# A sixteen-sublayer network on eight cores: another order of the two samples' stages, and unread matmuls at other places

**Profiler page.** The page is one execution under the profiler, slowest core; times in us unless marked ns, Lnnn a source line. Parts: engine busy times, 40 slices in busy tenths (PEclk is TensorE's granted clock), DMA queues, the critical chain, the costliest instruction groups (busy, mean ns, idle before and its releaser), DMA issues.

```text
span 973.4 us, 13492 instructions; the slowest of 8 cores (955.4 to 973.4 us)
## 1 busy us (share of the span) xinstructions
PE 764.3 (79%) x5020; PEld 511.1 (53%) x5020; DVE 589.8 (61%) x1439; ACT 398.0 (41%) x891; POOL 220.6 (23%) x280
## 2 busy tenths in 40 slices
PE   5000389998996769999998898789888987798987
PEld 3000365665565545665676555554564456456776
DVE  4999866454657877677237555654645347736653
ACT  1300035455465425664344453155413332564332
POOL 3445564123400415134000000000000120012121
PEclk8555688688798959998599999799986699799999
DMA  7940000000000000000010000110011001100000
GB/s 201 300 135 0 0 1 1 1 1 1 0 2 0 1 0 1 1 2 0 1 34 12 24 1 2 34 35 2 2 33 34 2 1 33 35 3 0 2 1 11
DMA packets 18769, 23.08 MB, mean 24 GB/s; under 512 B 4496, under 2 KB 15504, under 8 KB 18448
## 3 DMA queue, kind: packets, MB, share of 16 engines
q1 hardware_dynamic: 18704, 22.23, 7.8%
HBM read 15.47 MB, written 0.26 MB: 16 GB/s over the span
## 4 chain that ended last, share of the span: by engine, by line
PE 45%; DVE 33%; POOL 5%; ACT 5%; SPq 5%; issue 4%; DMA 2%; DVEq 1%; POOLq 0%; ACTq 0%
PE psum L1299 6%; PE psum L475 5%; SPq L955 4%; DVE maxima L1157 4%; PE psum L1371 2%; PE psum L502 2%; PE psum L483 2%; POOL rstd L430 2%; PE psum L1085 2%; PE psum L1060 2%; PE psum L1333 2%; DVE arena L678 2%; PE psum L1303 2%; DMA qk<-arena 2%; PE psum L1269 1%
## 5 line engine op out<-in xcount | busy, mean ns | idle before, releaser
L475 PE MATMUL psum<-L0a_wqkv,ident 128*128 128x192 f32 x766 | 177.3, 372 | 5.8 <-DMA L0a_wqkv<-in_L0a_wqkv 5.8
L475 PEld LDWEIGHTS psum<-L0a_wqkv,ident 128*128 128x128 f32 x766 | 142.1, 215 | 30.4 <-issue 29.4
L429 POOL TENSOR_SCALAR rstd<-mv 128x2 f32<-128x2 f32 (+3 forms) x56 | 12.2, 217 | 564.6 <-DVE mv L416 323.8
L1157 DVE TENSOR_REDUCE maxima<-psum 128x4 f32<-128x1024 f32 (+1 forms) x64 | 72.0, 1151 | 59.0 <-PE psum L1035 58.5
L926 ACT ACTIVATE arena<-psum 128x512 f32<-128x512 f32 (+1 forms) x128 | 69.5, 570 | 60.1 <-PE psum L1085 59.8
L483 PE MATMUL psum<-ident,tok 128*128 128x128 f32 x52 | 12.2, 322 | 96.7 <-DVE tok L656 84.5
L1299 PE MATMUL psum<-arena 64*128 64x128 f32 (+1 forms) x256 | 63.9, 379 | 0.9 <-ACT arena L1428 0.7
L1442 ACT ACTIVATE arena<-psum,maxima 128x128 f32<-128x128 f32 (+1 forms) x128 | 49.2, 391 | 36.6 <-DVE maxima L1510 35.9
L483 PEld LDWEIGHTS psum<-ident,tok 128*128 128x128 f32 x52 | 6.5, 155 | 104.4 <-DVE tok L656 85.5
L430 POOL TENSOR_TENSOR rstd<-rstd,minus_half 128x2 f32<-128x2 f32 (+3 forms) x58 | 56.6, 975 | 4.8
L1470 POOL TENSOR_TENSOR arena<-arena,minus_half 128x8 f32<-128x8 f32 x32 | 54.1, 1691 | 2.7
(11 more groups left out here) (423 smaller groups left out, 1689.7 us busy)
## 6 DMA issues: line engine op xcount, KB each, us to landing
qk<-arena SPq DMA_DIRECT2D x96, 64.0 KB
L1f_w<-in_L1f_w SPq DMA_DIRECT2D x2, 2048.0 KB, 15.5
L0f_wqkv<-in_L0f_wqkv SPq DMA_DIRECT2D x2, 768.0 KB, 8.2
L3b_dec<-in_L3b_dec SPq DMA_DIRECT2D x1, 768.0 KB, 8.7
L0f_w<-in_L0f_w SPq DMA_DIRECT2D x2, 341.0 KB, 8.7
L0a_w<-in_L0a_w SPq DMA_DIRECT2D x2, 256.0 KB, 5.6
L0f_wo<-in_L0f_wo SPq DMA_DIRECT2D x2, 256.0 KB, 8.5
L2f_w<-in_L2f_w SPq DMA_DIRECT2D x2, 256.0 KB, 9.2
```

The source lines that it names most:

```text
L475: pe.matmul(bank(s, quiet[s], 192, 320), w["ident"][:], w["L0a_wqkv"][:, 0:192], start=True, stop=True, skip_group_check=True)
L1157: dve.tensor_reduce(maxima[s][:, at:at + 4].rearrange("p (i h) -> p h i", h=2), psum[s][:, first * BANK:(first + 2) * BANK].rearrange("p ( ...
```

**Old kernel.**

| what | value |
|---|---|
| time, median of 3 runs | 981.15 us (971.06 to 987.91) |
| the profiled execution: its time, and the span of its slowest core | 975.15 us, 973.4 us |
| spans of the 8 cores | 955.4 to 973.4 us |
| mean granted TensorE clock, slowest core and fastest core | 0.854 and 0.875 |
| busy on the slowest core: TensorE matmuls, VectorE, ScalarE, GpSimd | 764.3, 589.8, 398.0, 220.6 us |

**Computes.**

```python
x = x + _L0_attn_a_ref(_layernorm(x), ...)   # differential attention, 16 heads, and an MLP
x = x + _L0_ffn_ref(_layernorm(x), ...)      # two layers of local attention and a gated MLP
x = x + _L0_attn_b_ref(_layernorm(x), ...)   # RWKV scan over the tokens
x = x + _L0_ffn_ref(_layernorm(x), ...)      # the same two local layers
x = x + _L1_attn_a_ref(_layernorm(x), ...)   # attention, 16 heads of 8
x = x + _L1_ffn_ref(_layernorm(x), ...)      # 8 experts
x = x + _L1_attn_b_ref(_layernorm(x), ...)   # attention, 16 heads of 8, with biases
x = x + _L1_ffn_ref(_layernorm(x), ...)
x = x + _L2_attn_a_ref(_layernorm(x), ...)   # causal differential attention
x = x + _L2_ffn_ref(_layernorm(x), ...)      # MLP with ternary weights
x = x + _L2_attn_b_ref(_layernorm(x), ...)   # grouped attention with rotary positions
x = x + _L2_ffn_ref(_layernorm(x), ...)
x = x + _L3_attn_a_ref(_layernorm(x), ...)   # convolution, linear scan, gated MLP
x = x + _L3_ffn_ref(_layernorm(x), ...)      # MLP with ternary weights
x = x + _L3_attn_b_ref(_layernorm(x), ...)   # retention
x = x + _L3_ffn_ref(_layernorm(x), ...)

def _layer(x, wqkv, qs, ksc, wo, lg, lb, w1, b1, w2, b2):   # a local layer of _L0_ffn_ref
    q, k, v = jnp.split(shift_token(x) @ wqkv, 3, axis=-1)
    ...
    q, k = rotary_xpos(l2norm(q) * qs, l2norm(k) * ksc)
    x = x + local_attention(q, k, v) @ wo
    ...
    a, g = jnp.split(h @ w1 + b1, 2, axis=-1)
    return x + (a * jax.nn.gelu(g, approximate=False)) @ w2 + b2
```

**Change tried.** For every engine the string of `TURNS` is another permutation of the same digits: 230 of TensorE's 736 places hold the other sample's number, 262 of VectorE's 732, 226 of ScalarE's 640, 10 of GpSimd's 152 and 2 of SyncE's 40. `WARM` names other stages and counts: 202 unread matmuls ahead of stages of sample 0 (176 before) and 222 ahead of stages of sample 1 (207 before), 424 in all (383 before). No stage's instructions are changed, and each sample's stages keep their order. The diff, cut:

```diff
 TURNS = {
     "gpsimd":
-        "01001100010101010100110110100000000111111111000000000111111111001010000000001111"
+        "01001011000101100100110110100000010011111111000000000111111111001010000000001111"
...
     "tensor":
-        "00110000001110010000100100010010110011011000010101000101100001101011100110101000"
-        "11110001110100100101011011100110001010110010011010010010101110101101110110101111"
+        "00110000001110001010010000110100101000100110010101010010010001010111010100110100"
+        "01110110110101000101011010101010011010101010101001010010101110101011101110110111"
...
     "sync":
-        "0000111011000011101100010110110001011011",
+        "0000111011000011101100011010110001011011",
 }
...
 WARM = (
-    {0: 6, 3: 5, 4: 5, 8: 1, 11: 2, 21: 2, 44: 1, 62: 1, 66: 1, 67: 1, 83: 1, 85: 4, 86: 2, 87: 1, 88: 4,
-     107: 4, 117: 1, 124: 1, 134: 2, 140: 2, 143: 2, 152: 1, 153: 1, 155: 1, 158: 1, 159: 3, 160: 1,
-     174: 5, 176: 5, 179: 3, 182: 3, 187: 1, 188: 3, 191: 1, 192: 1, 194: 3, 195: 1, 196: 1, 215: 6,
-     228: 6, 230: 1, 231: 1, 232: 8, 235: 4, 237: 4, 239: 2, 242: 1, 249: 1, 250: 1, 251: 1, 271: 9,
-     284: 8, 294: 2, 299: 2, 303: 2, 312: 1, 335: 1, 340: 1, 347: 2, 349: 3, 355: 2, 356: 1, 357: 2,
-     358: 2, 364: 4, 366: 13, 367: 1},
-    {0: 3, 1: 3, 4: 3, 6: 1, 8: 1, 26: 1, 34: 1, 38: 1, 39: 1, 40: 1, 63: 6, 73: 2, 76: 3, 77: 3, 79: 2,
-     81: 3, 82: 3, 83: 3, 84: 3, 85: 1, 100: 1, 107: 1, 111: 1, 117: 1, 122: 1, 133: 2, 147: 1, 151: 4,
-     152: 9, 154: 4, 157: 5, 158: 1, 159: 7, 172: 1, 174: 1, 178: 2, 189: 4, 192: 1, 193: 1, 196: 3,
-     213: 5, 230: 1, 236: 1, 242: 1, 245: 1, 248: 1, 249: 5, 252: 2, 269: 3, 270: 2, 288: 1, 301: 2,
-     302: 9, 305: 8, 307: 13, 309: 5, 310: 1, 311: 7, 331: 1, 332: 1, 336: 1, 337: 2, 340: 1, 343: 1,
-     344: 3, 345: 5, 350: 13, 356: 3, 358: 1, 359: 1, 366: 8, 367: 2},
+    {0: 8, 2: 5, 3: 9, 4: 5, 7: 3, 8: 1, 9: 1, 11: 2, 21: 1, 30: 4, 44: 1, 59: 1, 66: 3, 67: 1, 80: 1,
+     83: 1, 85: 4, 86: 3, 88: 2, 107: 4, 117: 1, 123: 2, 134: 2, 139: 1, 144: 8, 152: 1, 153: 1, 156: 1,
+     157: 1, 160: 2, 171: 1, 172: 3, 173: 1, 174: 7, 176: 3, 177: 1, 179: 1, 182: 4, 187: 1, 188: 3,
+     194: 3, 196: 1, 213: 5, 214: 1, 215: 3, 228: 5, 230: 1, 235: 4, 237: 2, 238: 2, 239: 2, 244: 1,
+     250: 1, 269: 4, 271: 2, 284: 8, 294: 2, 299: 1, 303: 1, 305: 2, 307: 1, 308: 2, 311: 2, 327: 1,
+     331: 1, 339: 1, 348: 1, 349: 1, 350: 2, 352: 4, 354: 3, 363: 3, 364: 7, 366: 13, 367: 4},
+    {0: 1, 1: 2, 4: 3, 7: 3, 26: 2, 34: 2, 38: 1, 39: 2, 40: 2, 63: 6, 77: 5, 78: 1, 79: 3, 80: 2, 81: 3,
+     82: 2, 83: 3, 84: 3, 85: 1, 100: 1, 117: 3, 120: 3, 133: 2, 140: 2, 147: 5, 151: 4, 152: 6, 154: 4,
+     157: 5, 159: 5, 172: 1, 177: 1, 179: 2, 189: 4, 193: 1, 196: 4, 213: 8, 235: 1, 238: 2, 239: 3,
+     242: 1, 249: 5, 269: 3, 288: 1, 298: 1, 299: 2, 302: 8, 303: 1, 305: 5, 306: 3, 307: 14, 309: 4,
+     311: 7, 331: 1, 334: 4, 336: 2, 340: 1, 342: 2, 343: 2, 345: 5, 350: 15, 354: 3, 356: 5, 363: 2,
+     366: 10, 367: 1},
 )
```

More of the change, by code:

```diff
@@ L87 @@
     "gpsimd":
-        "01001100010101010100110110100000000111111111000000000111111111001010000000001111"
-        "111111000000000111111111000111010011010011000101011100010101010110100111",
+        "01001011000101100100110110100000010011111111000000000111111111001010000000001111"
+        "111111000000000111111111000111010011010011000101101100010101010110100111",
     "scalar":
-        "00110011010001001000100000010101001011010001011000101010101111011011010011010101"
-        "00000101011010001101001101100010101011011111001111011010100111001010010010000000"
@@ L93 @@
[L93 to L98, removed]
@@ L99 @@
-    "tensor":
-        "00110000001110010000100100010010110011011000010101000101100001101011100110101000"
-        "11110001110100100101011011100110001010110010011010010010101110101101110110101111"
[L102 to L108, removed]
+        "00110101010001000110000010001010100010101100100110010010101111010110110101010100"
@@ new lines @@
+        "01000101011001010010101010110100101011011110101111011010100111001010001100000000"
+        "00100101011010001010110111011101101101011010100010100100101000101010011001101011"
+        "01011011011101101110100101000011010100110010001000110111001000000011001100101011"
+        "10111011111101111011100101000110111011000010110101000100111110100101000000000011"
+        "00001001110101011011111101111101110101010001010110110010001100111011010101100100"
+        "01000000000100010011000010111111111011110111011011100010010101100010011100101001"
@@ new lines @@
+        "10010000000111000100001001101111011110101110111110111100100101100110101100110111",
+    "tensor":
+        "00110000001110001010010000110100101000100110010101010010010001010111010100110100"
+        "01110110110101000101011010101010011010101010101001010010101110101011101110110111"
+        "11010100101000000000100100001011011001010010101001110010101110101010101010110001"
+        "11001011100010100101010110101001101010100110101010101110101011100111111101001000"
+        "10100101000000000101010010111001001101010101101101110010111011011011000010011100"
+        "01010101101110110011111111110010010000000000000001010101011101010110011010110101"
+        "01011110101011101011100011001100100100110001110101011111111100100100000000001001"
+        "00101011010010010101001010101111111101011101101110011010111010010010000000011000"
+        "01101010010100110001010101100110101111010111011011101110110010100110011010101011"
@@ L109 @@
         "0011010101101111",
     "vector":
[L111 to L120, removed]
+        "00110100100110001011101000100001101110110001001001011100000011001110101000110001"
+        "10100101110011101010111000000010110101000111001011100100111110011011100001010001"
@@ new lines @@
+        "00101001011100100110010011000101010010110010100011111000110111011011011011011010"
+        "00100001110000100100011101010101101111101101101101000100100101010000100111010110"
+        "01001011000100110101010101001001011010010110101101010110101011110110101111100110"
+        "10010111010000010010010001110100011101101110011000011000010101101001110011110110"
+        "11011010010101011001010101011101000101001000010011001011100011110100010110000110"
+        "01001101000111011111101100101101001101101000101001000111011001011110000000011111"
@@ L121 @@
+        "00010010101001001110101111000110110110010011000101101011101001110101100111000110"
+        "101111010111",
     "sync":
-        "0000111011000011101100010110110001011011",
+        "0000111011000011101100011010110001011011",
 }
 WARM = (
[12 rows of a table removed]
[12 rows of a table added]
 )
```

**Predicted.** The prediction took TensorE, 45% of the chain of waits, and its clock as the limit. From 981 us it added 9 for unread matmuls, took off 23 for the clock and nothing for the order: 967 us, range 938 to 994.

**Outcome.** The edit saved 4.4% of the run time.

The change makes the kernel faster: 925.38 us, median of 4 runs (924.86 to 1007.46), against 976.11 us for the kernel before in the same session (965.55 to 987.91); the ratio is 0.9555, 95% interval 0.949 to 0.962. In some runs of several kernels the cores of one die have a lower clock than the others and the time is longer; ratios leave those runs out, which keeps the 1007 us out here and leaves a single run of one experiment (the new order with the old unread matmuls).

A forecast was written before the change was run, and what follows sets the result against it.

The forecast's parts named there:

- the starting point: Time of the kernel before from which the forecast counted: 981 us.
- nothing net from the order itself: Whole kernel: the new order of stages was put at no net gain, though fewer waits between samples were thought possible.
- The clock's term: TensorE at the lower clock: a little over half of 41 us was expected back, 23 us.
- five stretches of 20 us: Windows with TensorE busy but clock averaging 0.50 to 0.65: 82 us at the lower level, at most 41 us to regain.
- The price used: Where TensorE is the limit, each microsecond at the lower clock holds work taking half at the higher level.
- The mechanism behind that term: On TensorE, the change could end some idle gaps after which the clock falls; this underlay the 23 us.
- The added unread work: On TensorE, 41 more unread matmuls at 0.231 us per instruction: 19 us of work, about 9 us on the path.
- The way to a slower kernel: Stages put too early, two new gaps with clock falls, nothing recovered: 1024 us; chance 0.13 for slower by over 2%.

**Why the prediction was wrong.**

The forecast was 967 us, 938 to 994, with an even chance of a change within 2%. The kernel took 925.4 us: the direction was right, the size was not, and the time lies below the range. About 5 us of the miss are the starting point, 981 us where the kernel before took 976.1 over all four runs. The rest lies in the terms. On core 0, the slowest in both profiles, the span fell by 49.7 us: the matmuls that are read took 38.2 us less, the time in which TensorE has no matmul fell by 19.6 us, and unread matmuls took 8.0 us more.

**The main cause is the new order, with unread matmuls in place.** With the new order and the old unread matmuls the median core took 925.1 us, against 961.2 before and 919.6 with the whole change; with the old order and the new unread matmuls the ratio to before was 0.9988. The kernel's own time, that of its slowest core, fell from 976.1 to 948.5 us by the order alone, and to 925.4 only with the new unread matmuls as well. The change pays in two ways. On a core near the middle the time in which TensorE has no matmul falls by 19.7 us, and the matmuls that are read take 30.7 us less, since 86.6 us instead of 153.8 are spent at 1.2 GHz; 11.1 us more of unread matmuls stand against that.

**The step that failed: "nothing net from the order itself".** The forecast put the waits of one sample's stage behind the other's at zero, without a row or a reason for it. The whole change takes 19.7 us off the time without a matmul on the middle core, and the order with the old unread matmuls 9.3 us. With no unread matmuls at all the time without a matmul was 191.3 us in the new order and 209.5 in the old on the median of the eight cores, a saving of 18.2 us by the order alone.

**The clock's term was too small.** It was put at 23 us, a little over half of what five stretches of 20 us could give. The trace gives 30.7 us on a middle core and 38.2 on core 0, the slowest (581.5 to 543.3 us of read work). One of the five, at 750 to 770 us, is a fall that only two of the eight cores had; on the other cores the gain came from stretches that the list left out, such as 178 to 202 us. The price used was right, half of the time at the lower level: 63.3 us less of read work stands there on the middle core (108.4 to 45.2 us by the clock record), and 30.7 us were won. The Trainium skill, page "TensorE: Matmul & The Clock Gate", section "HAM oscillation — how this bites in real kernels", likewise counts half of the throttled time as the penalty; the trace agrees, with 30.7 of 63.3 us.

**The mechanism behind that term was only partly right.** It was put as idle gaps after which the clock falls. The longest fall, 37 us from 452 us on, does follow on a gap: TensorE had idled for 2 us of the 10 us ahead, the last 1.26 us in a wait for GpSimd. But what it cost is its length, 36.96 us of work in 37, and the idle time ahead does not account for that: another fall of the same core, at 602 us, followed on 2.1 us of idle time in 10 and ended at 605 us. The long fall began when both samples had finished their 512-column projections and lay side by side in the score and value steps of local attention. That this is what kept the clock down is not shown: in the new order the same steps, with no 512-column projection between 440 and 460 us either, run at the higher level, and with the new unread matmuls they mostly do in the old order too. With the change in the first four sublayers alone, where this happens, the ratio was 0.9641; with it in the other twelve alone, 0.9848. The order does not hold the clock up by itself either: with no unread matmuls the read work takes 694.2 us in the new order and 677.5 in the old on the median of the eight cores, so that in the profiled runs the median core ends only 2.9 us earlier (994.5 and 997.4 us) for all the waits it saves; the two kernels' times, 998.2 and 1017.3 us, lie 19 us apart.

**The added unread work was put too high, and what it brings was missed.** The forecast was 19 us of busy time, about 9 of them on the path; busy time rose by 8.0 us on core 0 and 11.1 on a middle core, as an unread matmul instruction took 0.219 us of busy time on core 0 instead of 0.231. No run shows the share on the path by itself, so that 9 is near these is chance. In the new order the new unread matmuls add 12.4 us of busy time on the middle core and take 10.4 us off the time without a matmul, so most of them stand in waits; at the same stages of the old order they cost 18.1 us of work and waiting and bring 18.1. And in the new order they make the cores alike: with the old unread matmuls one core took 946.7 us and another 920.2, with the new ones all took 917.7 to 923.7. Since the slowest core is the time, that is worth 948.5 less 925.4, 23 us, four times what the median core gains (925.1 to 919.6). The 948.5 us are one run; the next shortest of that kernel took 949.4 us, with two cores at 943.6 and 947.6.

**The way to a slower kernel** that was named, stages put too early and two new long falls, did not come about; one new fall did, 17 us from 367 us on, on five of the eight cores. What stays open: which of the few hundred exchanged places end the falls at 178 and 452 us was not tried, nor why one core catches a fall that its neighbour with the same program escapes.

**What to carry to other kernels.**

Where two independent streams share TensorE, look at the granted clock of each order, not only at its waits: here TensorE did 113 and 128 matmuls in windows of 20 us where it had done 78 and 77, and it looked just as busy at the lower clock. Place unread matmuls for one order and judge the two together: moved to the other order with the same stage numbers, their gain of 18 us in clock was paid back as 18 us of work and waiting, and with none at all the new order's median core was only 2.9 us ahead of the old one's in the profiled runs. Read more than one core: the quickest core of the runs without unread matmuls showed the read work alike in both orders (667.1 and 666.0 us), the median of the eight cores 16.7 us apart. When the slowest of many cores is the time, look at the spread of the cores too: the new places of the unread matmuls moved the median core by 5.5 us and the kernel by 23.

**What the runs showed of the hardware.**

The clock can stay at 1.2 GHz while TensorE is busy: 36.96 of 37 us on a core of the kernel before, at 0.50 throughout. Two cores with the same program in one execution differed by 26.5 us (920.2 and 946.7), with 89.9 and 157.5 us at the lower level and 0.5 us apart in time without a matmul. And unread work of 160 to 175 us of busy time made the kernel faster: without it the old order took 1.0477 of its time and the new one, against the kernel before, 1.0265 where it takes 0.9555 with it.
